# Graph attention on one core: a 256-row table stretch per 128 edges, eight per group, in place of a 384-row stretch per 256 edges

## The diff under test

Each tile of 128 edges gets a stretch of its own, 256 rows from the first row of its first edge. Every tile then has two chunks: 16 head products per group in place of 20, and the one-hot pass over the odd tiles alone falls away. SyncE issues eight loads of 64 KB per group in place of four of 96 KB, each behind a load of its first row number into a register. The setup stage makes the keys and first rows by tile in place of by pair.

```diff
-PAIR_CHUNKS = 3
+CHUNKS = 2
...
-                    for q in range(PAIRS):
-                        first = sp.value_load(chip.pair_base[0:1, bass.ds(g * PAIRS + q, 1)], min_val=0, max_val=plan.n * rel)
+                    for q in range(SUB):
+                        first = sp.value_load(chip.tile_base[0:1, bass.ds(g * SUB + q, 1)], min_val=0, max_val=plan.n * rel)
                         sp.dma_start(win[:, b, q, :, :], table[bass.ds(first, span), 0:D].rearrange("(c p) d -> p c d", p=P))\
                             .then_inc(win_loaded[b], 16)
...
                 def hot_chunk(b, c):
-                    if c == PAIR_CHUNKS - 1:
-                        odd = [t[:, :].rearrange("p (q i e) -> p q i e", i=2, e=P)[:, :, 1, :] for t in (hot[:, b, c, :], keys[:, b, :])]
-                        v.tensor_scalar(odd[0], odd[1], row_id[:, c:c + 1], None, ALU.is_equal)
-                    else:
-                        v.tensor_scalar(hot[:, b, c, :], keys[:, b, :], row_id[:, c:c + 1], None, ALU.is_equal)
+                    v.tensor_scalar(hot[:, b, c, :], keys[:, b, :], row_id[:, c:c + 1], None, ALU.is_equal)
...
                     v.tensor_reduce(top[:, :], turn_ps, AX.X, ALU.max).then_inc(top_ready, 1)
-                    if ahead:
-                        hot_chunk(b % 2, 1)
                     dve.wait_ge(max_ready, g + 1)
...
                     if ahead:
-                        hot_chunk(b % 2, 2)
+                        hot_chunk(b % 2, 1)
                         dve.drain().then_inc(hot_ready, 1)
...
                 def heads(b, q):
                     for j in (2 * q, 2 * q + 1):
-                        chunks = PAIR_CHUNKS - 1 + j % 2
-                        for c in range(chunks):
+                        for c in range(CHUNKS):
                             last = nc.tensor.matmul(head_ps[b][:, j * D:(j + 1) * D], hot[:, b, c, j * P:(j + 1) * P],
-                                                    win[:, b, q, c, :], start=(c == 0), stop=(c == chunks - 1))
+                                                    win[:, b, j, c, :], start=(c == 0), stop=(c == CHUNKS - 1))
```

More of the change, by code:

```diff
@@ L24 @@
 SLOPE = 0.01
-PAIR = 2 * P
-PAIRS = SUB // 2
-PAIR_CHUNKS = 3
+CHUNKS = 2
 NEAR = 40
@@ L61, in __init__ @@
         assert self.windows * WIN <= self.npad - WIN
-        assert (n - 1) * rel + PAIR_CHUNKS * P <= self.read_blocks * P * rel
+        assert (n - 1) * rel + CHUNKS * P <= self.read_blocks * P * rel
         assert n % (BLK * 2 * WD) == 0 and e % CAP == 0
@@ L99, in __init__ @@
         self.base = sb("base", [1, plan.groups], I32)
-        self.pair_base = sb("pair_base", [1, plan.groups * PAIRS], I32)
+        self.tile_base = sb("tile_base", [1, plan.groups * SUB], I32)
         self.slow = sb("slow", [1, 4], I32)
@@ L110, in nodes, with setup_stage @@
         self.wide = sb("wide", [P, plan.npad])
-def setup_stage(nc, plan, chip, src, dst, etype, pair_keys):
+def setup_stage(nc, plan, chip, src, dst, etype, tile_keys):
     G, cols = plan.groups, plan.groups * SUB
@@ L127, in setup_stage @@
         valid = sb("valid", [P, cols])
-        worst, flag, base_f = sb("worst", [P, 1]), sb("flag", [1, 4]), sb("base_f", [1, G * PAIRS])
-        pair_key, known = [sb(f"pair_key{i}", [P, GROUP]) for i in range(len(halves))], sb("known", [P, GROUP])
+        worst, flag, base_f = sb("worst", [P, 1]), sb("flag", [1, 4]), sb("base_f", [1, G * SUB])
+        tile_key, known = [sb(f"tile_key{i}", [P, GROUP]) for i in range(len(halves))], sb("known", [P, GROUP])
         missed, off = sb("missed", [P, len(halves)]), sb("off", [P, 2])
@@ L157, in _ @@
                     sp.wait_ge(key_ready, i + 1)
-                    sp.dma_start(pair_keys[first:end], pair_key[i][0:end - first, :]).then_inc(keys_stored, 16)
+                    sp.dma_start(tile_keys[first:end], tile_key[i][0:end - first, :]).then_inc(keys_stored, 16)
                 sp.wait_ge(keys_stored, 16 * len(halves))
@@ L186, in turned, with tile_rows @@
                                           .rearrange("p (j g) -> p g j", g=P)[:, 0:end - first, :])
[L188 to L192, removed]
+                def tile_rows(i, rows):
+                    ends, types, key = raw[0][i][0:rows, :], raw[2][i][0:rows, :], tile_key[i][0:rows, :]
+                    by_tile = ends.rearrange("g (j e) -> g j e", e=P)
+                    nc.vector.tensor_tensor(key.rearrange("g (j e) -> g j e", e=P), by_tile,
+                                            broadcast(by_tile[:, :, 0], 2, P), ALU.subtract)
                     nc.vector.tensor_scalar(known[0:rows, :], ends, 0.0, None, ALU.is_ge)
@@ L196, in pair_rows @@
                     dve.drain().then_inc(key_ready, 1)
[L197 to L201, removed]
+                    nc.vector.scalar_tensor_tensor(out=raw_f[0:rows, 0, :], in0=key, scalar=1.0 - CHUNKS * P, in1=key,
+                                                   op0=ALU.add, op1=ALU.mult)
                     dve.drain()
@@ L221, in _ @@
                 for i, (first, end) in enumerate(halves):
-                    pair_rows(i, end - first)
+                    tile_rows(i, end - first)
                 dve.drain()
@@ L267, in _ @@
                 nc.vector.tensor_copy(chip.slow[:, 0:3], flag[:, 1:4])
-                dst_0 = dst_f[0:1, :].rearrange("p (q i) -> p q i", i=2)[:, :, 0]
-                nc.vector.tensor_scalar(base_f[:, :], dst_0, 0.0, None, ALU.max)
+                nc.vector.tensor_scalar(base_f[:, :], dst_f[0:1, :], 0.0, None, ALU.max)
                 dve.drain()
-                nc.vector.tensor_copy(chip.base[:, :], base_f[:, :].rearrange("p (g q) -> p g q", q=PAIRS)[:, :, 0])
+                nc.vector.tensor_copy(chip.base[:, :], base_f[:, :].rearrange("p (g j) -> p g j", j=SUB)[:, :, 0])
                 dve.drain()
@@ L274, in _ @@
                 dve.drain()
-                nc.vector.tensor_copy(chip.pair_base[:, :], base_f[:, :])
+                nc.vector.tensor_copy(chip.tile_base[:, :], base_f[:, :])
                 dve.wait_ge(from_pe, 3)
@@ L2319, in _, with attention_stage @@
                         pe.reg_add(item, item, 1)
-def attention_stage(nc, plan, chip, table, efeat, pair_keys):
+def attention_stage(nc, plan, chip, table, efeat, tile_keys):
     G, rel, bf16 = plan.groups, plan.rel, mybir.dt.bfloat16
-    span = PAIR_CHUNKS * P
+    span = CHUNKS * P
     loops = (G - AHEAD) // BUFS
@@ L2339, in attention_stage @@
         srow = sb("srow", [P, BUFS, SUB, 2 * D + 1])
-        ef, win = sb("ef", [P, 2, SUB, D]), sb("win", [P, 2, PAIRS, PAIR_CHUNKS, D])
-        keys, hot = sb("keys", [P, 2, GROUP]), sb("hot", [P, 2, PAIR_CHUNKS, GROUP])
-        row_id, near = sb("row_id", [P, PAIR_CHUNKS]), sb("near", [P, NEAR, SUB], bf16)
+        ef, win = sb("ef", [P, 2, SUB, D]), sb("win", [P, 2, SUB, CHUNKS, D])
+        keys, hot = sb("keys", [P, 2, GROUP]), sb("hot", [P, 2, CHUNKS, GROUP])
+        row_id, near = sb("row_id", [P, CHUNKS]), sb("near", [P, NEAR, SUB], bf16)
         arg, th, prod, att = sb("arg", [P, SUB, D]), sb("th", [P, SUB, D]), sb("prod", [P, SUB, D]), sb("att", [P, SUB])
@@ L2367, in load_keys @@
                 def load_keys(g, b):
-                    sp.dma_start(keys[:, b, :], broadcast(pair_keys[g], 0, P)).then_inc(keys_loaded[b], 16)
+                    sp.dma_start(keys[:, b, :], broadcast(tile_keys[g], 0, P)).then_inc(keys_loaded[b], 16)
                 def load_win(g, b):
-                    for q in range(PAIRS):
-                        first = sp.value_load(chip.pair_base[0:1, bass.ds(g * PAIRS + q, 1)], min_val=0, max_val=plan.n * rel)
+                    for q in range(SUB):
+                        first = sp.value_load(chip.tile_base[0:1, bass.ds(g * SUB + q, 1)], min_val=0, max_val=plan.n * rel)
                         sp.dma_start(win[:, b, q, :, :], table[bass.ds(first, span), 0:D].rearrange("(c p) d -> p c d", p=P))\
@@ L2413, in _ @@
             def _(pool):
-                nc.gpsimd.iota(row_id[:, :], pattern=[[P, PAIR_CHUNKS]], base=0, channel_multiplier=1,
+                nc.gpsimd.iota(row_id[:, :], pattern=[[P, CHUNKS]], base=0, channel_multiplier=1,
                                allow_small_or_imprecise_dtypes=True).then_inc(ids_set, 1)
@@ L2497, in _ @@
                     dve.wait_ge(keys_loaded[g], 16)
-                    for c in range(PAIR_CHUNKS):
+                    for c in range(CHUNKS):
                         hot_chunk(g, c)
@@ L2532, in heads @@
                     for j in (2 * q, 2 * q + 1):
-                        chunks = PAIR_CHUNKS - 1 + j % 2
-                        for c in range(chunks):
+                        for c in range(CHUNKS):
                             last = nc.tensor.matmul(head_ps[b][:, j * D:(j + 1) * D], hot[:, b, c, j * P:(j + 1) * P],
-                                                    win[:, b, q, c, :], start=(c == 0), stop=(c == chunks - 1))
```

(13 more changed lines are left out.)

## The computation

```python
h_proj = jnp.einsum('nd,rde->rne', h, relation_weight)      # 32 relations
t_r = h_proj[etype, src]
h_r = h_proj[etype, dst]
att = jnp.sum(t_r * jnp.tanh(h_r + efeat), axis=-1)
seg_max = jax.ops.segment_max(att, dst, num_segments=N)
att_exp = jnp.exp(att - seg_max[dst])
denom = jax.ops.segment_sum(att_exp, dst, num_segments=N)
h_nb = jax.ops.segment_sum(h[src] * (att_exp / denom[dst])[:, None], dst, num_segments=N)
```

## Baseline

| what | value |
|---|---|
| median of 3 runs | 6709.01 us (6705.4 to 6713.45) |
| the profiled execution's own time | 6737.86 us |
| its span | 6736.1 us |
| PE busy | 5506.7 us (82%) |
| DVE busy | 4117.4 us (61%) |
| POOL busy | 1730.6 us (26%) |
| DMA queue q1 (SyncE's loads) | 683729 packets, 772.23 MB |
| DMA queue q0 (GpSimd's gathers) | 53984 packets, 110.54 MB |

### Its profile

How to read it: one execution, slowest core, us unless ns; L and a number is a source line. 1 busy time by engine, 2 the same in 40 slices (tenths; PEclk the granted TensorE clock), 3 DMA queues, 4 the chain that set the end, 5 groups by cost and what they waited for, 6 DMA issues and landing times. The chain is left out here.

```text
span 6736.1 us, 136397 instructions
## 1 busy us (share of the span) xinstructions
PE 5506.7 (82%) x48205; PEld 4952.8 (74%) x48205; DVE 4117.4 (61%) x6286; ACT 1213.0 (18%) x2280; POOL 1730.6 (26%) x1666
## 2 busy tenths in 40 slices
PE   4948888775733335599999969899999999999996
PEld 3946776675721134599999923599999999999995
DVE  5559997113179988677777732355555555555554
ACT  0006665000011200111111113211111111111111
POOL 0010000000000000000000000277777777777770
PEclk9999998798965556699999955555555555555555
DMA  0012333484810000255555446655555555555550
GB/s 24 0 25 121 133 126 127 163 297 180 298 26 0 0 2 4 72 163 164 164 162 165 144 177 291 226 155 153 152 152 152 152 151 152 152 152 151 153 151 14
DMA packets 737781, 883.68 MB, mean 131 GB/s; under 512 B 599955, under 2 KB 607872, under 8 KB 712141
## 3 DMA queue, kind: packets, MB, share of 16 engines
q1 hardware_dynamic: 683729, 772.23, 35.6%
q0 software_dynamic: 53984, 110.54, 6.9%
HBM read 689.25 MB, written 193.29 MB: 131 GB/s over the span
## 5 line engine op out<-in xcount | busy, mean ns | idle before, releaser
L2535 PE MATMUL psum<-a_win,a_hot 128*128 128x64 f32 x8080 | 1844.9, 420 | 8.4 <-DMA a_win<-relations 8.4
L2423 POOL DMA_INDIRECT a_srow<-relations,a_idx x1616 | 1692.8, 1048 | 556.5 <-issue 519.4
L2535 PEld LDWEIGHTS psum<-a_win,a_hot 128*128 128x128 f32 x8080 | 1782.5, 332 | 24.1 <-issue 8.5
L872 PE MATMUL psum<-lin_planes,lin_counts 128*128 128x192 bf16 x7650 | 669.3, 249 | 182.6 <-DMA lin_counts<-count_store 119.0
L872 PEld LDWEIGHTS psum<-lin_planes,lin_counts 128*128 128x128 bf16 x7650 | 641.6, 99 | 207.5 <-issue 203.0
L1857 PE MATMUL psum<-e_msg,e_hot 128*128 128x64 f32 x5200 | 618.5, 276 | 0.0
L1857 PEld LDWEIGHTS psum<-e_msg,e_hot 128*128 128x128 f32 x5200 | 596.4, 192 | 0.0
L702 DVE TENSOR_TENSOR lin_hot<-lin_hot_iota,lin_cur 125x1024 bf16<-125x1024 bf16 (+1 forms) x742 | 582.0, 857 | 22.7 <-issue 16.2
L809 ACT CAST lin_counts<-psum 128x500 bf16<-128x500 f32 (+1 forms) x689 | 410.1, 711 | 862.4 <-PE psum L854 858.7
L1844 PE MATMUL psum<-e_now,e_lines 128*128 128x64 bf16 x8100 | 476.5, 193 | 40.0 <-DVE e_lines L1750 38.9
L2514 ACT ACTIVATE a_weight<-a_masked 128x320 f32<-128x320 f32 x202 | 166.6, 825 | 1708.0 <-DVEq L2479 1708.0
(11 more groups left out here) (404 smaller groups left out, 6225.6 us busy)
## 6 DMA issues: line engine op xcount, KB each, us to landing
e_lines<-edge_keys SPq DMA_DIRECT2D x200, 832.0 KB, 5.0
lin_counts<-count_store SPq DMA_DIRECT2D x100, 1600.0 KB, 6.2
a_keys<-pair_keys SPq DMA_DIRECT2D x202, 512.0 KB, 4.7
relations<-r_rows SPq DMA_DIRECT2D x49, 2048.0 KB, 6.3
count_store<-lin_counts SPq DMA_DIRECT2D x50, 1600.0 KB, 5.2
a_win<-relations SPq DMA_DIRECT2D x808, 96.0 KB
a_ef<-in_edge_attr_dram SPq DMA_DIRECT2D x201, 256.0 KB, 3.4
a_srow<-relations,a_idx POOLq DMA_INDIRECT x1616
```

Of the source, the lines that this page charges most:

```text
L872: last = self.nc.tensor.matmul(lin.sum_ps[s], lin.counts[:, s, h, :], lin.planes[:, h, :], start=(h == 0), stop=(h == plan.nb - 1))
L2423: pool.indirect_dma_start(out=srow[:, b, j, 0:2 * D], out_offset=None, in_=table, in_offset=bass.IndirectOffsetOnAxis(ap=idx[:, b, j:j + 1 ...
L2535: last = nc.tensor.matmul(head_ps[b][:, j * D:(j + 1) * D], hot[:, b, c, j * P:(j + 1) * P], win[:, b, q, c, :], start=(c == 0), stop=(c = ...
```

## Expected

SyncE was the likely new bound at 11.0 to 11.15 us per group, against 11.19 us for TensorE: about 20 us saved, some 10 us given back by setup and first stretches. Expected 6700 us, range 6645 to 6800 us.

## Timing with the edit

About level: a run takes 0.46% more time than it did.

The kernel after takes 6737.42 us, median of six runs, beside 6710.26 us for the kernel before: a ratio of 1.0046, 95% interval [1.0033, 1.0059]. It is slower by 27 us, although TensorE does a fifth less in the head products.

What follows compares the result with a forecast made beforehand.

Steps and rivals of the forecast that it cites:

- most of the saving would not be seen: Attention stage: of about 380 us over 202 groups from TensorE alone, only 20 us in all is saved.
- 1.9 us per group: TensorE in the attention stage: taking off 8 of 40 head instructions alone would bring 11.19 to 9.3 us per group.
- other bounds: Attention stage: GpSimd's gathers at 10.85 us and SyncE's stream at 11.0 to 11.15 us per group.
- the gathers, put at 10.85 us: GpSimd, attention stage: 11.0 us per group with its own issue, estimated at 10.85 us without VectorE's half pass.
- SyncE's new stream: SyncE's issue in the attention stage: 10.95 us per group, 11.1 us with the loop's branch; the likely new bound.
- 8.8 were put down: SyncE, attention stage: eight stretches take 8.8 us per group, at 1.21 us a step and 0.37 us for one issue.
- 1.24 and 0.15 were put down: SyncE, attention stage: 1.24 us more to the end of the keys' issue; 10.95 becomes 11.1 us with the loop's branch.
- the 0.91 us to the next first stretch: SyncE, attention stage: from the end of the heads to the first stretch, read as 0.89 us.
- a step of 1.21 us: SyncE, attention stage: one stretch to the next takes 1.21 us, most of it the register load.
- a gain of 20 us: Whole attention stage: about 0.1 us per group saved with SyncE as the new bound, 20 us in all.
- The strongest counter-case of the prediction: Attention stage: SyncE, without slack, delivers stretches and keys late; 0.5 us more per group, ending at about 6800 us.
- some 10 us for the longer setup and the first stretches together: Setup and start of the stage: the longer setup and first stretches give back some 10 us of the saving.

## Review

### Why the prediction was wrong

- **The main cause of the loss is SyncE's instruction stream.** With eight stretches per group, each behind a load of its first row number into a register, SyncE needs 11.30 us per group and never waits; TensorE's pace in the kernel before was 11.22 us per group. With half of the register loads taken out, and the number of stretches and of bytes kept, the group fell to 10.56 us and the kernel to 6608.73 us; with one unused register load added it rose to 11.86 us and the kernel to 6846.71 us.
- **That most of the saving would not be seen was right.** The prediction credited 1.9 us per group to TensorE, which would have brought it to 9.3 us, and said that other bounds would hide most of it. They hid all: with the old 20 products put back beside the eight loads the kernel took 6736.33 us, the time of the kernel after (6737.42 us). With the smaller work and the old four loads it took 6590.78 us. So some 120 us were there, and the loads took them and 27 us more. Two sizes on the way were off without deciding anything: TensorE's busy time fell by 1.30 us to 9.92 us, and the gathers, put at 10.85 us, fitted into groups of 10.56 us.
- **The right engine was named, and its term was mis-sized.** The prediction read SyncE's new stream off the old trace as 10.95 us, 11.1 us with the loop's branch, and forecast a new bound of 11.0 to 11.15 us. It is 11.30 us over the stage. In the trace of the kernel after, eight stretches take 8.90 us on average (8.98 and 8.82) where 8.8 were put down; features and keys take 1.23 us to the end of the keys' issue in one group and 1.65 us in the next, which holds the loop's branch, 1.44 us on average where 1.24 and 0.15 were put down; the 0.91 us to the next first stretch is as it was read. These two groups give 11.26 us, the stage as a whole 11.30 us. The prediction also called most of a step of 1.21 us the register load; the load with its register arithmetic and range check is about half, 0.56 us for one more and 0.68 us for one fewer.
- **0.2 us decided the sign.** The forecast stood 0.1 us under TensorE's pace, the truth 0.08 us over it. An error of 2% in one term, between two streams that are 1% apart, left no ground for a gain of 20 us, nor for a chance of faster (0.4) above that of slower (0.35).
- **Late stretches and keys came, as a consequence.** The strongest counter-case of the prediction, that SyncE would deliver late and cost 0.5 us per group, is the right mechanism with a smaller price: TensorE waits 1.10 us for stretches in each group and VectorE 1.30 us for keys, but TensorE's busy time is 1.30 us shorter, which pays for most of it, and 0.08 us per group is left.
- **What the groups do not explain.** 201 groups lose 15.5 us. In the trace the first group starts 12.7 us later: 2.4 us of that are there at the end of setup (408.3 and 410.7 us for the first product of the degree stage) and 2.5 us arise between the start of the stage before the attention and the first group, where the prediction had put some 10 us for the longer setup and the first stretches together. The other 7.8 us come up in stages that the change does not touch; the kernel before with its stretches split into eight loads, whose setup is the old one, has 6.7 us of the kind. Why they differ is open.

### What to carry to other kernels

Write down the issue stream of the loading engine as a time of its own, per iteration: the page does not count it as busy, and here it was 6.2 us of 11.2 before the change and all of 11.3 after it. What the finer loads cost here was issue and register loads, not bytes: four more loads were free while the stream fitted under the slowest engine, and ate 1.8% and more once it did not. When two streams come out within a few per cent of each other, a forecast of the small gain between them has no sign.

### What was not expected of the hardware

- Fetching one row number from SBUF into a register of SyncE cost more than a DMA's issue: 0.56 us for one more per group, beside 0.37 us for an issue. The load instruction is 0.28 us of that; register arithmetic and a range check come behind it.
- With 16 products and four register loads per group, 128 KB and four DMAs more per group left the group at 10.56 us, with the DMA share at 0.66 in place of 0.60.
- TensorE's clock stayed at 0.50, its 1.2 GHz level, in the attention stage also where the engine was busy for only 837 of 1000 us, in the run with one more register load. In the last stage it differed between two profiled executions: the same products ran at 0.50 in 70 us before (6621 to 6691 us) and at 0.97 in 38 us after (6650 to 6688 us), in both after 12.12 us in which TensorE idled; why is open.
